# A decoder layer on eight cores: every engine's program written as one straight list of calls, in a new order

### What is the reference?

```python
x = x + attn(layernorm(x))     # with its own gamma, beta; returns its output plus its input
x = x + cross_attn(layernorm(x), ctx_512)
x = x + ffn(layernorm(x))
# attn: Q, K, V = split(ln(X) @ W_in + b_in); K, V = rotary(K), rotary(V)
#       A = 0.5 * sum over tokens of (K/|K|) * (V/|V|) + 0.5
#       (A * Q) @ W_out + b_out + X
# cross_attn: 32 query heads of 16, 8 key/value heads, softmax over 128 tokens
# ffn: probs = softmax(x @ W_r.T + b_r); top 2 of 8 experts; for each of the 2:
#       z1 = (x @ A1) masked to the expert;  h = gelu(x @ W1.T + b1 + 2 * z1 @ B1)
#       z2 = (h @ A2) masked;  res += w_k * (h @ W2.T + b2 + 2 * z2 @ B2)
```

### Which lines change?

Loops and helpers that went over a group are written out as single calls, each for one row or one chunk, and the calls of every engine stand in a new order. `stats_x`, `norm_x` and `make_base` take one row; the sum of a chunk's two experts (`add_hidden`) and its high part (`high_sum`) are calls of their own, apart from `weigh_hidden` and `high_weighted`; the division and the addition of the attention's output are separate calls. Waits that stood between the calls moved into the first call that needs them. The chains of VectorE and GpSimd count their steps straight through, where they had counted by group. The operations, their shapes and their buffers stay. In the cut below, lists of calls are parts of the new order; the old calls between them are shown for GpSimd, and elsewhere in part (the full list of before is above).

```diff
+            load_x(0)
+            load_x(1)
+            load_piece(0)
+            load_columns()
+            load_piece(1)
+            load_piece(2)
+            load_piece(3)
+            load_piece(4)
+            load_piece(6)
+            load_piece(5)
+            load_piece(7)
+            load_bkv()
+            load_rope()
+            load_piece(8)
+            load_rows()
+            load_piece(13)
+            load_piece(9)
+            load_keys()
+            load_piece(12)
+            load_piece(10)
+            load_values()
+            load_piece(11)
+            load_piece(14)
...
+            query_padding()
+            keys_ones()
+            value_padding()
             norm_scales(0)
-            pool.memset(kT[:, :, :, :], 1.0).then_inc(s_kmade, 1)
-            pool.memset(Qp[:, :, :, :, :], 0.0).then_inc(s_qmade, 1)
-            pool.memset(vx[:, :, :, :], 0.0).then_inc(s_vmade, 1)
-            pool.wait_ge(s_vmade, 1)
-            pool.memset(vx[:, :, :, DH:DH + 1], 1.0).then_inc(s_vmade, 1)
             norm_scales(1)
-
-            pool.wait_ge(s_rope, 16)
-            l1.begin(0)
             token_weights(0, 0)
             rotate_parts(0, 1)
+            add_bout(0, 0)
             rotate_sum(0, 1)
             token_weights(0, 1)
-            l1.end()
-
-            pool.wait_ge(s_rows, 16 * N_ROWS)
-            add_bout(0, 0)
             add_bout(0, 1)
-            xc.begin(0)
-            l1.begin(1)
+            rotate_parts(1, 0)
             query_norm(0, 0)
-            low_weights(W_OUT + 4, 0, 4)
+            token_weights(1, 0)
+            rotate_sum(1, 0)
+            low_weights(12, 0, 4)
+            low_weights(12, 2, 4)
+            low_weights(12, 1, 4)
+            low_weights(12, 3, 4)
+            low_weights(13)
             query_norm(0, 1)
-            for part in (1, 2):
-                low_weights(W_OUT + 4, part, 4)
-            rotate_parts(1, 0)
-            rotate_sum(1, 0)
-            token_weights(1, 0)
-            low_weights(W_OUT + 4, 3, 4)
-            low_weights(W_OUT + 5)
-
-            wait_split(pool, W_OUT + 5)
+            token_weights(1, 1)
             rotate_parts(1, 1)
             rotate_sum(1, 1)
-            token_weights(1, 1)
-            l1.end()
             add_bout(1, 0)
             add_bout(1, 1)
             ffn_norm(0, 0)
             ffn_norm(0, 1)
-            xc.end()
-
-
-            xc.begin(1)
-            for b in range(GB):
-                query_norm(1, b)
-            for c in range(FC):
-                low_weighted(0, c)
+            query_norm(1, 0)
+            query_norm(1, 1)
+            low_weighted(0, 0)
+            low_weighted(0, 1)
...
-            def make_base(g):
+            def make_base(g, b):
 
                 act.wait_ge(base1.sem, base1.count(g))
-                act.wait_ge(pool_n1.sem, pool_n1.count(g))
-                for b in range(GB):
-
-                    act.wait_ge(xn_rdy.sem, xn_rdy.count(g, b + 1))
-                    act.activation(X[:, g, b, :], X[:, g, b, :], ACT.Identity, scale=nrm[:, g, 6, b:b + 1], bias=nrm[:, g, 5, b:b + 1]).then_inc(base_rdy.sem, 1)
+                act.wait_ge(pool_n1, NORM_STEPS * (g + 1))
+                act.wait_ge(xn_rdy.sem, xn_rdy.count(g, b + 1))
+                act.activation(X[:, g, b, :], X[:, g, b, :], ACT.Identity, scale=nrm[:, g, 6, b:b + 1], bias=nrm[:, g, 5, b:b + 1]).then_inc(base_rdy.sem, 1)
...
+            def load_gelu():
+                act.activation(table_load[:, :], ones[:, 0:1], ACT.Gelu_apprx_tanh)
...
-            def high_hidden(g, c):
+            def high_weighted(g, c):
                 act.wait_ge(t2_rdy.sem, t2_rdy.count(g, c + 1))
                 if c >= 2:
 
                     act.wait_ge(u2_used.sem, u2_used.count(g, c - 1))
                 act.activation(t2s[:, c % 2, 0, :], T2[:, c % 2, :], ACT.Copy).then_inc(t2_hi.sem, 1)
+
+            def high_sum(g, c):
...
+            gelu1(0, 0)
+            gelu1(0, 1)
+            gelu2(0, 0)
+            gelu2(0, 1)
+            high_weighted(0, 0)
+            gelu1(0, 2)
+            high_weighted(0, 1)
+            high_sum(0, 0)
+            high_sum(0, 1)
+            gelu1(0, 3)
+            second_queries(1, 0, 0)
+            gelu2(0, 2)
...
+            high_weights(20)
+            load_gelu()
+            high_weighted(0, 11)
...
             router_exps(1)
-
-            act.activation(table_load[:, :], ones[:, 0:1], ACT.Gelu_apprx_tanh)
-
-            act.wait_ge(out_st.sem, out_st.count(0))
-
-
-            for c in range(FC + 2):
-                if c < FC:
-                    gelu(1, c, H1, f1_ps, h1_rdy, hs_rdy)
-                if c >= 2:
-                    high_hidden(1, c - 2)
-                if 1 <= c <= FC:
-                    gelu(1, c - 1, H2, f2_ps, h2_rdy, t2_rdy)
+            gelu1(1, 0)
+            gelu1(1, 1)
+            gelu2(1, 0)
+            gelu2(1, 1)
+            high_weighted(1, 0)
+            high_weighted(1, 1)
+            high_sum(1, 0)
+            gelu1(1, 2)
+            high_sum(1, 1)
...
                 dve.bn_aggr(mv[:, g, norm, b, :], stat[:, g, b, :]).then_inc(sig_.sem, 1)
 
-            def stats_x(g):
+            def stats_x(g, b):
                 dve.wait_ge(x_in[g], 16)
-                for b in range(GB):
-                    stats(st1, g, 0, b, stats1)
-
-            def norm_x(g):
+                stats(st1, g, 0, b, stats1)
+
+            def norm_x(g, b):
 
                 dve.wait_ge(norm1.sem, norm1.count(g))
-                for b in range(GB):
-                    dve.tensor_scalar(xn1[g][:, b, :], X[:, g, b, :], mv[:, g, 0, b, 0:1], nrm[:, g, 4, b:b + 1], ALU.subtract, ALU.mult).then_inc(xn_rdy.sem, 1)
+                dve.tensor_scalar(xn1[g][:, b, :], X[:, g, b, :], mv[:, g, 0, b, 0:1], nrm[:, g, 4, b:b + 1], ALU.subtract, ALU.mult).then_inc(xn_rdy.sem, 1)
 
...
                 dve.tensor_tensor(T2[:, s, :], H2[:, s, :], rhoB[:, :], ALU.mult).then_inc(t2_rdy.sem, 1)
+
+            def add_hidden(g, c):
+
+                s = c % 2
                 dve.wait_ge(t2_rdy.sem, t2_rdy.count(g, c + 1))
...
+            stats_x(0, 0)
+            stats_x(0, 1)
+            stats_x(1, 0)
+            stats_x(1, 1)
+            norm_x(0, 0)
+            norm_x(0, 1)
+            norm_x(1, 0)
             low_weights(0)
+            low_xn(0, 0)
             low_weights(1)
+            low_weights(2)
+            norm_x(1, 1)
+            low_weights(3)
+            low_weights(4)
             low_xn(0, 1)
+            low_weights(5)
...
+            divide_values(0, 0, 0)
+            take_max(0, 1, 0)
+            take_max(0, 1, 1)
+            take_max(0, 1, 2)
             low_product(1, 1)
+            take_max(0, 1, 3)
+            make_a(1, 1)
             split_qa(1, 0)
+            add_attention(0, 0, 0)
+            take_max(0, 1, 4)
+            take_max(0, 1, 5)
+            take_max(0, 1, 6)
+            take_max(0, 1, 7)
+            divide_values(0, 0, 1)
...
+            weigh_hidden(1, 0)
+            add_hidden(1, 0)
+            weigh_hidden(1, 1)
+            add_hidden(1, 1)
+            low_sum(1, 0)
+            low_sum(1, 1)
+            weigh_hidden(1, 2)
+            add_hidden(1, 2)
+            weigh_hidden(1, 3)
+            add_hidden(1, 3)
+            low_sum(1, 2)
+            weigh_hidden(1, 4)
+            add_hidden(1, 4)
+            weigh_hidden(1, 5)
+            low_sum(1, 3)
+            add_hidden(1, 5)
+            low_sum(1, 4)
...
-            keep_warm(AB[0], WARM_UP[0])
+            keep_warm(3, 90)
             turn_xn(0, 0)
+            keep_warm(3, 36)
             turn_xn(0, 1)
-            keep_warm(AB[0], WARM_UP[1])
+            turn_xn(1, 0)
             project_kv(0, 0, 0)
             project_kv(0, 0, 1)
-            turn_xn(1, 0)
-            turn_xn(1, 1)
             project_kv(0, 1, 0)
             project_kv(0, 1, 1)
+            project_q(0, 2)
...
             turn_back(0, 1, 1)
+            project_y(1, 1, range(0, 4))
             adapter_and_router(0, 0)
             turn_h3(0, 1)
+            keep_warm(2, 24)
             adapter_and_router(0, 1)
+            hidden(0, 3)
+            hidden(0, 2)
+            hidden(0, 1)
+            keep_warm(4, 16)
             turn_routing(0)
+            hidden(0, 0)
...
             turn_routing(1)
+            hidden(1, 0)
+            first_hidden(1, 0)
+            hidden(1, 1)
+            first_hidden(1, 1)
+            first_hidden(1, 2)
+            hidden(1, 3)
+            second_hidden(1, 0)
+            second_hidden(1, 1)
+            hidden(1, 4)
+            first_hidden(1, 3)
+            first_hidden(1, 4)
+            hidden(1, 5)
+            second_hidden(1, 2)
...
+            width_out_last(1, 14)
             turn_z2(1)
-            for b in range(GB):
-                adapter_up(1, b, YL[b])
+            width_out_last(1, 15)
+            adapter_up(1, 0)
```

(240 more changed lines are left out.)

767 lines of the change are left out of this document (455 added, 312 removed).

### What did one profiled run look like?

How to read it: one execution, slowest core, us unless ns; L and a number is a source line. 1 busy time by engine, 2 the same in 40 slices (tenths; PEclk the granted TensorE clock), 3 DMA queues, 4 the chain that set the end, 5 groups by cost and what they waited for, 6 DMA issues and landing times.

```text
span 282.9 us, 5162 instructions; the slowest of 8 cores (274.4 to 282.9 us)
## 1 busy us (share of the span) xinstructions
PE 244.5 (86%) x1970; PEld 159.8 (56%) x1970; DVE 179.4 (63%) x371; ACT 136.1 (48%) x278; POOL 86.4 (31%) x116
## 2 busy tenths in 40 slices
PE   7699988999486896599987997879999979999994
PEld 7665833566064332388765886533345855777751
DVE  1779868588258464675896489774565655544454
ACT  2598747467365253035765552644500446444440
POOL 1796693799921000110111011420101012111120
PEclk9888888888655685578867888899999999999999
DMA  6999564401700000076040000000001000000001
GB/s 168 333 326 226 88 139 160 151 0 32 264 2 0 0 2 0 0 194 255 2 151 1 2 0 2 0 1 2 0 0 39 37 0 3 2 0 2 0 3 74
DMA packets 10392, 18.85 MB, mean 67 GB/s; under 512 B 3456, under 2 KB 4480, under 8 KB 9728
## 3 DMA queue, kind: packets, MB, share of 16 engines
q1 hardware_dynamic: 10368, 18.52, 22.3%
HBM read 17.47 MB, written 1.05 MB: 65 GB/s over the span
## 4 chain that ended last, share of the span: by engine, by line
PE 45%; issue 15%; POOL 9%; DVE 4%; ACT 4%; DVEq 0%; POOLq 0%; ACTq 0%
PE bank L1532 13%; PE bank L1489 11%; POOL ffn_scratch L556 4%; PE bank L1439 3%; PE bank L1352 3%; PE bank L1423 2%; PE bank L1446 2%; PE bank L1509 2%; PE bank L1378 2%; POOL w L486 1%; PE bank L1494 1%; PE bank L1495 1%; POOL region_b L520 1%; PE bank L1263 1%; PE bank L1510 1%
## 5 line engine op out<-in xcount | busy, mean ns | idle before, releaser
L717 ACT ACTIVATE OUT<-bank,cols 128x256 f32<-128x256 f32 x64 | 29.8, 469 | 52.9 <-PE bank L1495 44.7
L556 POOL TENSOR_TENSOR ffn_scratch<-ffn_scratch 128x256 f16<-128x256 f32 x32 | 23.4, 731 | 103.5 <-ACT ffn_scratch L724 103.5
L1489 PE MATMUL bank<-xnT_then_h3T,w 128*128 128x256 f16 x384 | 53.0, 297 | 0.0
L1532 PE MATMUL bank<-w_in_and_w_out_then_w,hs 128*128 128x512 f16 x192 | 46.8, 381 | 0.7 <-DVE w_in_and_w_out_then_w L844 0.7
L1489 PEld LDWEIGHTS bank<-xnT_then_h3T,w 128*128 128x128 f16 x384 | 40.1, 106 | 9.3
L1047 DVE TENSOR_TENSOR hs<-ffn_scratch,hs 128x256 f16<-128x256 f32 x32 | 21.6, 675 | 32.3 <-ACT hs L726 32.3
L1532 PEld LDWEIGHTS bank<-w_in_and_w_out_then_w,hs 128*128 128x128 f16 x192 | 18.0, 98 | 19.6 <-issue 3.1
L935 DVE TENSOR_REDUCE Qp<-bank 128x4 f32<-128x512 f32 x32 | 20.2, 685 | 3.7 <-PE bank L1403 3.7
L477 POOL TENSOR_TENSOR nrm<-mv,small 128x1 f32<-128x1 f32 x8 | 1.8, 223 | 67.4 <-DVE mv L851 67.4
L1494 PE MATMUL bank<-zT,lb1h 128*128 128x256 f16 x64 | 18.0, 292 | 1.0 <-DVE rhoB L1018 0.6
L1495 PE MATMUL bank<-zT,lb1l 128*128 128x256 f16 x64 | 17.9, 292 | 0.0
(11 more groups left out here) (214 smaller groups left out, 500.8 us busy)
## 6 DMA issues: line engine op xcount, KB each, us to landing
hs<-in_w1t SPq DMA_DIRECT2D x4, 1024.0 KB, 5.9
region_b<-in_w2t SPq DMA_DIRECT2D x4, 1024.0 KB, 9.4
X<-in_x SPq DMA_DIRECT2D x2, 512.0 KB, 6.9
hs<-in_w_in SPq DMA_DIRECT2D x2, 512.0 KB, 6.9
region_b<-in_w_in SPq DMA_DIRECT2D x2, 512.0 KB, 10.9
region_b<-in_w_out SPq DMA_DIRECT2D x1, 1024.0 KB, 16.4
region_b<-in_b1t SPq DMA_DIRECT2D x2, 512.0 KB, 6.2
out_x<-OUT SPq DMA_DIRECT2D x4, 256.0 KB, 2.1
```

The source lines that it names most:

```text
L556: pool.tensor_tensor(t2s[:, s, 1, :], T2[:, s, :], t2s[:, s, 0, :], ALU.subtract).then_inc(t2_lo.sem, 1)
L717: act.activation(out[:, c % 2, :], HB[g][c][:, 0:T], ACT.Gelu_apprx_tanh, bias=b1c[:, c:c + 1], scale=1.0 / (SX * SW)).then_inc(done.sem, 1)
L1489: mm(HB[g][c][:, 0:T], w1[:, wp, k, cs], h3T[:, xp, k, :], start=(k == 0 and (xp, wp) == PASSES[0]), stop=False, skip_group_check=True)
L1532: mm(bank[:, :], hs[:, xp, c, b * S:(b + 1) * S], w2[:, wp, c, :], start=(c == 0 and (xp, wp) == PASSES[0]), stop=False, skip_group_check= ...
```

### How long did it take before?

| what | value |
|---|---|
| time, median of 3 runs | 282.45 us (280.26 to 284.42) |
| time of the profiled execution, and its span on the slowest core | 284.8 us, 282.9 us |
| spans of the 8 cores | 274.4 to 282.9 us |
| granted clock, mean of cores 0 to 3, of cores 4 to 7 | 0.847, 0.927 |
| busy: TensorE, VectorE, ScalarE, GpSimd | 244.5, 179.4, 136.1, 86.4 us |
| TensorE in the chain that ended last | 45% of the span |

### Did it help?

Change in run time: -12.8%.

The kernel takes 246.95 us after the change (median of 4 runs, the lowest 245.31), against 283.44 us for the kernel before in the same comparison; the ratio is 0.8724, 95% interval 0.8632 to 0.8817. That is about 36 us, where 9 us had been forecast. The spans of the 8 cores are 238.0 to 244.6 us.

What follows compares the result with a forecast made beforehand. TensorE was taken to bound the kernel only in part. Gains of 5, 3, 1.5 and 1 us, against about 1.3 us for the GELU table, gave 9 us net, from 282.45 to 273 us, range 264 to 283.

Steps and rivals of the forecast that it cites:

- the term for the first expert stage: First expert stage, 140 to 160 us: TensorE idle 3.3 us, chain through GpSimd's subtraction; the new order was to gain 3 us.
- The terms for attention, clock and start: Attention and routing of the first pair 5 us, clock in denser stretches 1 us, start 1.5 us, all forecast as gains.
- A third of the idle time: First pair's attention and routing, 60 to 120 us: a third of TensorE's 15.9 us idle, 5 us, was to be gained.
- the clock term: Denser stretches: a fuller clock granted to TensorE was to gain 1 us.
- The term for the start: Start: loads of x come first, where TensorE's real work waited 2.57 us for the norm; gain 1.5 us.
- GpSimd's weight splitting: Rotation of row (1,0) goes ahead of this splitting, whose last piece holds the chain for 4.04 us; no separate gain given.
- The charge for the GELU table: About 1.3 us lost: table loaded where it is still in place, and again after the second router.
- The rival: Second expert stage: irregular order makes TensorE wait 0.7 us in each of 16 chunks, 11 us, 290 us; slower by over 2%: 0.14.
- an order only lose there: Second pair's expert stage, 240 to 260 us: TensorE has no gap at full clock, so an order can only lose.

### Why was the prediction right in direction and wrong in size?

The prediction said 273 us (264 to 283), faster by 9 us; measured are 246.95 us against 283.44 us, a ratio of 0.8724 (0.8632 to 0.8817). The sign and the kind of gain (idle TensorE and a fuller clock, no work removed) were right; the size missed the range by 17 us, and the step that failed is the term for the first expert stage, forecast as 3 us and measured as some 18 to 20.

**Main cause of the outcome.** The largest part is the middle stage, where the first group's experts run beside the second group's attention. On core 6 it went from 94.8 to 74.5 us, 20.3 us of some 36, of which 2.1 us go with calls that moved to other stages; with the order of this stage alone put back the kernel took 270.61 us, 23.7 us more than after the change; on core 0 that were 18.2 us in this stage and 2.0 us in the last, at a lower clock. Before the change TensorE was idle in this stage 13.7 us. In the part where the experts run it was idle 11.3 us, 8.9 us of them in waits of the second group's query transposes and scores for VectorE's maxima and ScalarE's copies, and ScalarE waited 19.7 us, in 9 waits, for TensorE's expert term. Each chunk's chain goes TensorE, GELU, TensorE, GELU, product, sum, and the GELU two chunks on waits for the sum; every engine works its calls off in order, so a call of attention that waits for its own input holds the chain up. The new order takes chunks in pairs, with attention calls at other places; ScalarE's wait for that term fell to 2.8 us, TensorE's idle time in the stage to 0.1 us. With the end of the stage old, the experts' part took 37.3 us paired and 51.8 us unpaired, the attention calls at the same places to the nearest chunk, and 50.4 us unpaired with them at their old places. So this part's gain does not come without the pairs, and the new places alone give none of it, though they took TensorE's waits for the maxima from 6.4 to 0.7 us: unpaired, ScalarE then waited 19.2 us for VectorE's sums instead. Whether the pairs would do it at the old places was not run.

**The term for the first expert stage (3 us forecast) is the step that failed.** It was sized by one window of 20 us with 3.3 us idle and by TensorE's 4.4 us of waits for GpSimd's subtraction in the whole kernel, of which 2.1 us lie in this stage and 2.3 us in the last on the same core. But the whole stage on core 6, at nearly full clock (0.98), was 94.8 us long with 81.1 us busy: 13.7 us idle were in the trace, spread over many waits. The stage also passed on work, worth 2.1 us: 24 products of `hidden` went to the last stage and 24 clock-keeping products to the first (782 matmuls in the window before, 737 after). A third part had no term in the sum at all: the output product and the second group's attention at the end of the stage were laced into the last chunks. With the old order put back in that end alone the middle stage took 82.0 instead of 74.5 us, 7.5 us.

**The terms for attention, clock and start (5, 1 and 1.5 us) came to 13.6 us on core 6.** Idle time fell by 7.7 us (26.7 to 19.0) and busy time by 5.9 us (94.07 to 88.20) with the granted clock up from 0.86 to 0.97. In the first 60 us TensorE was busy 51.66 us before and 51.62 after, so the gain lies behind them: there 18.4 us were idle before and 10.6 after. "A third of the idle time", 5 us, was 3 us short, and the clock term, 1 us, several times too small: the denser order gained idle time and clock together. With only the second half of that stage back in its old order, the first routing came 11.1 us later on core 0; from 62 us on the old order was idle 5.8 us more and busy 5.4 us longer, at a clock of 0.76 instead of 0.92. Core by core the split differs: on core 1 it was 8.7 us more idle time and 1.6 us more busy time. The Trainium skill (TensorE: Matmul & The Clock Gate, "What's actually happening") says that the throttled rate is the default and activity releases the full one; the trace agrees: the stretch that is idle 16.1 of 56.4 us has the lower clock, 0.76, and the one that is idle 10.3 of 45.2 us the higher, 0.92.

**The term for the start (1.5 us)** shows on core 6 in the first transpose of x, at 9.8 instead of 11.3 us, and on core 2 in 0.2 us (11.37, before 11.58 us); TensorE's busy time at 60 us shows none of it. With the whole first stage in its old order, loads included, the kernel took 260.32 us, 13.4 us more than after the change. On core 0 the first routing came 14.6 us later with the whole stage old and 11.1 us later with its second half old, which leaves 3.5 us for loads, start and projections.

**GpSimd's weight splitting, read as holding the chain for 4.04 us,** was named as a place that the change feeds. It was not tried by itself. But the run with the second half of the first stage old kept GpSimd's early order new, and gave back 11.1 of the 14.6 us on core 0 nonetheless, so the splitting is no large part.

**The charge for the GELU table (1.3 us) did not reach the time.** The call that asks for the table while it is still in place loads nothing: both kernels have 4 loads. The load behind the second router comes later than before, as was said: at 183.02 us on core 6, for 1.28 us, just ahead of the last stage's first GELU. But TensorE works through `hidden` and `first_hidden` calls from 181.25 to beyond 188 us without a gap, and the last stage is 57.0 us long, 58.8 before. The Trainium skill (ScalarE: Activation LUTs, "What ACT_TABLE_LOAD costs") states 1283 ns for one, as the trace has it.

**The rival, waits in the second expert stage from its irregular order,** did not come either: that stage took 57.0 us on core 6, before 58.8 us, with 22 matmul records more than before (472 and 450). Nor could an order only lose there: the window of 20 us without a gap stood for a stage that was idle 6.7 us in all, 2.3 us of it in waits for GpSimd's subtraction, and after the change 3.5 us. The rival's own sum was off as well: 11 us on 282.45 us give 293.5 us, and not 290.

**What carries from one stage to the next.** With the first stage old, the middle stage took 74.7 to 78.9 us on the eight cores, after the change 74.5 to 75.6. By the traces this goes with the load of a piece of W2, for which ScalarE waits 3.3 us on core 0 there, with TensorE waiting 2.4 us behind it; no run changed that load by itself.

**Open** is what the pairs give with the attention calls at exactly their old places.

### What carries over to other kernels?

Where in-order engines hand a chain around, compare the length of a stage with the busy time of its bounding engine over the whole stage before sizing what an order can give: one row of that engine's waits gave 4.4 us here, the stage 13.7. Ask also what the other engines of the chain wait for: ScalarE's 19.7 us named the link that was late. Two chunks in hand, with two buffers each, filled such waits here. With one chunk in hand, calls of attention between a chunk's product and its sum cost much: ScalarE waited 29.8 us for sums, the kernel was no faster than before (281.54 us), and moving those calls behind the sums took the middle stage from 104.4 to 96.4 us.

### What did the runs show beyond expectation?

TensorE ran the whole middle stage, 74.5 us, at a granted clock of 1.00 with 74.38 us busy, on core 6, while the seven other cores did the same work in 74.5 to 75.6 us. And an order can be worse than either of the two it is mixed from: one chunk at a time with the attention calls at their new places took 104.4 us for the middle stage, everything old 92.7 us, and pairs with the same places and the same end 82.0 us.
